# Reordering the engines' work at three places of a two-layer transformer kernel

## The diff under test

- In a batch's last group, steps 14 and 15 compute the ratio of the step before ahead of the low part; step 15's own ratio moves from the end of the steps to behind the result of step 12 in the tail. ScalarE cuts the high part of step 13 between the two exponentials of step 15 and no longer in the tail.
- The last normalisation of batch 0 moves from VectorE to GpSimd, ahead of GpSimd's second group of batch 1. VectorE keeps the reciprocals. One of the two additions of expert results to the second half of the rows moves from unit 6 to before it, behind the result of step 14, and the later parts one unit forward.
- GpSimd's third sum of the weights moves from the start to step 8 of batch 0's first group. The cuts into high and low part move from steps 4 and 9 to 10 and 12, the turns from steps 8, 9, 13 and 14 to 11, 12, 14 and 15.

```diff
-    W2_HIGH, W2_LOW, W2_TURN = (4, 9), (4, 9), (8, 9, 13, 14)
+    W2_SUM, W2_HIGH, W2_LOW, W2_TURN = 8, (10, 12), (10, 12), (11, 12, 14, 15)
...
                     if m == 1 and s < NT:
                         project_out(s, 0)
+                    if last and s == STEPS0 - 1 and m == 1:
+                        high(s - 2)
                     act.wait_ge(nmax_ready[m], STEPS0 * it + s + 1)
...
                     take0(it + 1, n)
-                    if b and not out and n == 9:
-                        for h in range(2):
-                            ln_sqrt(b - 1, 3, h)
+                    if b and not out and n in (7, 9):
+                        ln_sqrt(b - 1, 3, (n - 7) // 2)
                 elif kind == "t":
-                    high(n)
+                    if not last or n > STEPS0 - 3:
+                        high(n)
...
+        def ln_root(b, k, h):
+            dve.wait_ge(ln_sd, 8 * b + 2 * k + h + 1)
+            nc.vector.reciprocal(rstd[:, tile(h, 4)], sd[:, tile(h, 4)]).then_inc(ln_rs, 1)
+
         def layernorm(b, k, h):
-            n = 8 * b + 2 * k + h + 1
-            dve.wait_ge(ln_sd, n)
-            nc.vector.reciprocal(rstd[:, tile(h, 4)], sd[:, tile(h, 4)]).then_inc(ln_rs, 1)
-            dve.wait_ge(ln_rs, n)
+            ln_root(b, k, h)
+            dve.wait_ge(ln_rs, 8 * b + 2 * k + h + 1)
...
                     maxima(s, 0)
+                    ahead = last and s >= STEPS0 - 2
+                    if ahead:
+                        mix(s - 1)
                     if s >= TURN_LAG:
                         low(s - TURN_LAG)
                     if s > NT:
                         project_out(s, 0, "t")
-                    if s >= 1:
+                    if s >= 1 and not ahead:
                         mix(s - 1)
...
-            mix(STEPS0 - 1)
+            if not last:
+                mix(STEPS0 - 1)
...
                     if b and not out and n == 2:
                         add_experts(b - 1, 0, TOP)
-                    elif b and not out and n in (6, 7, 8):
-                        add_experts(b - 1, 1, n - 6)
-                    elif b and not out and n in (10, 11):
-                        layernorm(b - 1, 3, n - 10)
+                    elif b and not out and n in (6, 7):
+                        add_experts(b - 1, 1, n - 5)
+                    elif b and not out and n in (8, 10):
+                        ln_root(b - 1, 3, n // 2 - 4)
...
                 elif kind == "v":
                     output(n)
+                    if b and not out and n == STEPS0 - 2:
+                        add_experts(b - 1, 1, 0)
+                    if last and n == STEPS0 - 4:
+                        mix(STEPS0 - 1)
...
+                if b == 0 and not out and n == W2_SUM:
+                    sum_w2(2 + W2_POOL)
                 if b == 0 and not out and n in W2_LOW:
                     low_w2(W2_LOW.index(n))
...
+        def normalise(b, h):
+            pool.wait_ge(ln_rs, 8 * b + 2 * 3 + h + 1)
+            pool.nop(nofuse=True)
+            for t in range(4 * h, 4 * h + 4):
+                nc.gpsimd.tensor_scalar(X[:, t, 0:HID], X[:, t, 0:HID], mv[:, t, 0:1], rstd[:, t:t + 1], ALU.subtract,
+                                        ALU.mult).then_inc(ln_done, 1)
...
             if b == 0:
-                for n in range(W2_POOL):
+                for n in range(W2_POOL - 1):
                     sum_w2(3 + n)
             attn0_group(b, 0, False, False)
+            if b:
+                for h in range(2):
+                    normalise(b - 1, h)
```

## What the kernel has to compute

```python
p1 = softmax(causal(q[:, :, :, 0] @ k[:, :, :, 0].T * scale))
p2 = softmax(causal(q[:, :, :, 1] @ k[:, :, :, 1].T * scale))
p = p1 - lam * p2                    # 8 heads, q and k of 128, v of 256
o = p @ v
o = o * rsqrt(mean(o * o) + eps) * subln_w * (1 - LAMBDA_INIT)
x = layernorm(x + o @ out_w.T + out_b)
...
hidden = fwht(silu(x @ W1.T) * (x @ W3.T))   # Walsh-Hadamard transform over 1024
x = layernorm(x + hidden @ W2.T)
...
x = layernorm(x + shared_expert(x) + routed_experts(x))   # the last normalisation
```

## Where the time went without the edit

| | |
|---|---|
| median of 3 runs | 1556.15 us (1555.81 to 1556.31) |
| the profiled execution's own time | 1557.1 us |
| its span in the profile | 1555.4 us |
| TensorE busy | 1490.9 us (96%) |
| VectorE busy | 1049.1 us (67%) |
| ScalarE busy | 946.3 us (61%) |
| GpSimd busy | 745.5 us (48%) |
| TensorE's mean granted clock | 0.994 |

### Profiler output for the unedited kernel

How to read it: one execution, slowest core, us unless ns; L and a number is a source line. 1 busy time by engine, 2 the same in 40 slices (tenths; PEclk the granted TensorE clock), 3 DMA queues, 4 the chain that set the end, 5 groups by cost and what they waited for, 6 DMA issues and landing times.

```text
span 1555.4 us, 30896 instructions
## 1 busy us (share of the span) xinstructions
PE 1490.9 (96%) x10366; PEld 1292.2 (83%) x10366; DVE 1049.1 (67%) x2838; ACT 946.3 (61%) x2060; POOL 745.5 (48%) x785
## 2 busy tenths in 40 slices
PE   8999999999999999899999999999999999999996
PEld 7889989899888677688988898998988876667885
DVE  6667666676736888474686776766766478865656
ACT  5767666675544677553667666666664447775453
POOL 3747646575460222453547375655765312234532
PEclk9999999999999999999999999999999999999998
DMA  4110000102120422134220200000022123313143
GB/s 140 35 69 5 15 28 3 40 5 93 52 64 18 78 48 55 32 118 140 99 85 15 82 5 18 27 13 27 5 104 62 43 53 61 53 41 129 59 133 112
DMA packets 48197, 88.03 MB, mean 57 GB/s; under 512 B 9600, under 2 KB 30480, under 8 KB 46928
## 3 DMA queue, kind: packets, MB, share of 16 engines
q1 hardware_dynamic: 43552, 75.28, 16.9%
q0 software_dynamic: 3744, 10.26, 1.9%
q10 hardware_dynamic: 768, 0.79, 0.2%
HBM read 60.18 MB, written 19.76 MB: 51 GB/s over the span
## 4 chain that ended last, share of the span: by engine, by line
PE 77%; DVE 10%; ACT 5%; issue 4%; POOL 2%; DMA 1%; SPq 0%; ACTq 0%; DVEq 0%; POOLq 0%
PE ps L414 19%; PE ps L416 19%; PE ps L415 19%; PE ps L1245 5%; PE ps L1226 4%; PE ps L952 4%; PE ps L1186 3%; PE ps L878 2%; DVE E L1834 2%; ACT PT L1620 2%; DVE PT_l L1818 1%; POOL xs L2491 1%; DVE nmax_part L2083 1%; DVE X L1974 1%; PE ps L842 1%
## 5 line engine op out<-in xcount | busy, mean ns | idle before, releaser
L1456 ACT ACTIVATE E<-E,nmax 128x128 f32<-128x128 f32 (+7 forms) x256 | 198.9, 777 | 123.6 <-DVE nmax L1834 120.9
L2353 POOL TENSOR_SCALAR E<-E,mixc 128x128 f32<-128x128 f32 (+7 forms) x128 | 95.8, 748 | 231.3 <-DVE mixc L1812 230.9
L1620 ACT ACTIVATE PT<-ps 128x512 f32<-128x512 f32 x288 | 154.2, 602 | 56.5 <-PE ps L1226 55.7
L414 PE MATMUL ps<-V_h,PT_h 128*128 128x256 f32 x576 | 165.4, 287 | 4.0 <-DVE O L1823 4.0
L416 PE MATMUL ps<-V_h,PT_l 128*128 128x256 f32 x576 | 162.9, 283 | 0.0
L415 PE MATMUL ps<-V_l,PT_h 128*128 128x256 f32 x576 | 162.8, 283 | 0.0
L1834 DVE CUSTOM_DVE_ANT_1 E<-ps,causal 128x768 f32<-128x768 f32 (+3 forms) x128 | 130.6, 1020 | 33.2 <-PE ps L416 31.9
L414 PE MATMUL ps<-K_h,Q_h 128*128 128x512 f32 (+3 forms) x384 | 141.1, 367 | 1.5 <-DVE Q_l L1756 1.1
L2413 POOL TENSOR_SCALAR_AFFINE_SELECT PT<-PT 128x256 f32<-128x256 f32 (+1 forms) x140 | 49.9, 362 | 180.4 <-ACT PT L1620 179.3
L416 PE MATMUL ps<-K_h,Q_l 128*128 128x512 f32 (+3 forms) x384 | 133.3, 347 | 0.0
L415 PE MATMUL ps<-K_l,Q_h 128*128 128x512 f32 (+3 forms) x384 | 133.2, 347 | 0.0
(11 more groups left out here) (271 smaller groups left out, 4703.4 us busy)
## 6 DMA issues: line engine op xcount, KB each, us to landing
Wa_raw<-in_wa SPq DMA_DIRECT2D x8, 1024.0 KB, 4.8
Fw_raw<-in_fa SPq DMA_DIRECT2D x32, 256.0 KB, 2.7
E_raw<-in_fe SPq DMA_DIRECT2D x8, 768.0 KB, 7.7
xs<-in_xs SPq DMA_DIRECT2D x2, 2967.0 KB, 12.3
Wa_raw<-in_wo SPq DMA_DIRECT2D x8, 512.0 KB, 3.5
yg<-ys SPq DMA_DIRECT2D x8, 512.0 KB, 5.5
xg<-xs SPq DMA_DIRECT2D x6, 645.0 KB, 8.3
KS<-QK_h SPq DMA_DIRECT2D x56, 64.0 KB
```

The lines of the kernel that those rows point to most:

```text
L414: nc.tensor.matmul(out, a_h, b_h, start=start, stop=False, **kw)
L1456: nc.scalar.activation(e[:, 0:w], e[:, 0:w], ACT.Exp, scale=-1.0, bias=nmax[:, s % 4, m:m + 1], accum_out=lsum[:, s % 4, m:m + 1]).then_in ...
L1620: nc.scalar.activation(PT[:, at:at + HALF], bank1(RING1 + n % RING1), ACT.Exp, scale=SCALE1).then_inc(t_used, 1)
L2353: nc.gpsimd.tensor_scalar(e2, e2, mixc[:, n % 4:n % 4 + 1], 1.0, ALU.mult, ALU.mult).then_inc(mix_scaled, 1)
```

## On the chip

About level: a run takes 0.24% more time than it did.

The changed kernel takes 1559.86 us (median of 26 runs, 1558.31 to 1562.99) against 1556.12 us of the kernel before (26 runs, 1554.37 to 1558.45): ratio 1.0024, with a 95% interval of 1.0018 to 1.0030. It is slower by 3.7 us. The profiled execution took 1558.94 us, its span is 1557.1 us.

The account below looks back on a forecast made before the run. TensorE was taken to bound the kernel, so only its idle spots and slow stretches counted: 3.1 + 3.3 - 2.6 = 3.8 us gained, less some that batch ends give back, for 1552.8 us, between 1549.5 and 1556.0.

Parts of the forecast that it names:

- The batch ends: End of each of two batches: TensorE's waits for GpSimd's mixed scores and VectorE's scaling go, 3.1 us gained in all.
- The first turn waits 4 to 5 us for GpSimd: Batch 0's first group, end of step 11: TensorE waits 4 to 5 us for the weights' low part, behind GpSimd's step 10.
- 0.5 us for a clock drop and ScalarE's fuller step: Batch 0's first group: ScalarE's fuller step 12 or a clock drop may add some 0.5 us to the new wait.
- 2.6 us net for the whole group: Batch 0's first group: idle time won, less the new wait and its additions, makes a net loss of 2.6 us.
- The 2.4 us of idle time: Batch 0's first group: 1.20 us at GpSimd's first mixing and 1.22 us from copies leaving step 9 go.
- Between the batches: Between the batches: work taken from VectorE and an earlier expert part free queries and values in time, about 3.3 us gained.
- The clock dip: Between the batches: the dip following the 1.9 us of idle time was expected to go with it, 1.3 us.
- The other side: New wait over 5 us, clock at half for several us, dip between batches stays: about 1558 us; chance of slower 0.06.

## Review

### Why the prediction was wrong

The kernel was forecast at 1552.8 us, a gain of 3.4 us, and took 1559.86 us, 3.7 us more than before. The main cause of the 3.7 us is the new schedule of the weights in batch 0's first group. Alone on the kernel before, it made it 8.7 us slower (1563.82 against 1555.15 us); taken out of the changed kernel, it left a gain of 3.3 us (1551.84 against 1555.15 us). The first Hadamard turn stands one step behind the cut that makes its low part. GpSimd gets to that low part only behind its mixing of the same step and a cut of other weights, and TensorE stood idle for 4.98 us until 76.82, then worked 5.3 us at half clock. With the third sum and the first cut one step earlier and the turns left alone, the idle time was 0.78 us, no half clock followed, and the kernel was 4.7 us faster than the changed one.

Point by point:

- *The batch ends: two waits of 1.5 us go, in each of two batches, 3.1 us.* Right in mechanism and nearly in size. The two waits went, and each batch's end became 1.8 us shorter (67.5 in place of 69.3 us); with the weights' schedule alone it stayed at 69.3. Which share the earlier ratio has and which the earlier high part was not tested.
- *The first turn waits 4 to 5 us for GpSimd.* Right: 4.98 us. It could be worked out before, since the durations of GpSimd's queue in the trace (1.6, 1.29 and 2.40 us) simply add up from the ratio on. Both ends of the wait came about 1 us earlier than forecast (71.84 to 76.8 in place of 73 to 77.8 us), so the difference held.
- *0.5 us for a clock drop and ScalarE's fuller step, 2.6 us net for the whole group.* This is the step that failed. The net loss of the group was 8.4 us, or 7.7 us from its first scores on (0.75 us arose before them, and also where the schedule was not changed). The clock stood at 0.50 for 5.3 us of work behind the idle stretch, which is 2.65 us. Two more waits of 0.74 and 1.15 us came behind it, the first for VectorE and the second for the second cut's low part. So the term that was put at 0.5 us measured 4.5 us.

  The 2.4 us of idle time that were to be won up to step 10 were too much as well. The two waits of 1.20 and 1.22 us went, but others grew or came in, one of them from 1.13 to 1.60 us: the waits up to there fell from 4.65 to 3.35 us, by 1.3 us. TensorE did come to step 10 2.4 us sooner (67.21 in place of 69.62 us), but 0.9 us of that are two turns of 0.45 us that only moved to a later place. From there on, 6.9 us of waits, 2.65 of clock, 0.9 of moved turns and 0.4 not placed make 10.8 us; less 2.4, 8.4 us. Filling the idle stretch with matmuls that nobody reads kept the clock at 1.00 and brought the group's end forward by 1.9 us, so the clock's part is shown; some of the 2.65 us comes back as a longer wait for VectorE.
- *Between the batches: 1.9 us of idle time and 1.3 us of half clock go, 3.3 us.* Wrong by a term that was never priced. The idle time at its old place did go, but the way into the second group came out only 1.2 us shorter in the changed kernel's trace, and 0.4, 0.3 and 0.2 us in the three other traces that have the normalisation on GpSimd. The prediction counted what VectorE sheds (eight normalisations of 0.34 us) and not what GpSimd takes up: 1.21 us each, 9.66 us in a row, ahead of its first mixing, for which TensorE then waits 2.6 us. With the normalisation back on VectorE, and the weights' schedule too as it was, TensorE waited 1.3 us for VectorE instead, and the way was 1.9 us shorter than before; the time of the kernel (1552.05 against 1551.84 us) did not differ measurably.
- *The clock dip goes with the idle time.* Only in one trace of four. The changed kernel's trace has no dip there, but with the weights' schedule put back the same 2.6 us wait was followed by one (granted clock 0.74 from 886 to 890 us), and so it was with the idle stretch filled (0.57 from 890 to 894 us) and with the first cut one step earlier (0.67 from 887 to 891 us). Idle time was moved, and the dip mostly came with it, so the 1.2 us of the one trace are the lucky case.
- *The other side: a wait over 5 us, half clock, the dip stays, 1558 us.* It named the two mechanisms that did the harm, and the chance of a slower kernel was put at 0.06. The clock should have been in the likeliest case: the trace of before already showed half clock behind 1.9 us of idle time (granted clock 0.58 from 882 to 886 us). With 2.65 in place of 0.5 us for it, and 1.2 in place of 3.3 us between the batches, the sum would have been near zero (3.1 + 1.2 - 4.75).

The Trainium skill says on the page "TensorE: Matmul & The Clock Gate", in Part 1, "What's actually happening", that the clock follows how busy the array has been recently. The traces agree: it fell within an idle stretch of 5 us, and stayed up when that was filled.

Two sizes stay open. 0.4 us of the first group's loss are not placed, nor is the cause of the 0.75 us before its first scores. And with the weights' schedule put back the kernel gained 3.3 us (by the interval 1.6 to 4.5 us), where the trace of the changed kernel had promised 4.8. In the trace of that run 0.8 us of the rest are half clock behind the wait between the batches, and 0.7 us the later start of the first scores.

### What to carry to other kernels

When work moves from a full engine to an emptier one, price it on the engine that receives it, and look at what stands behind it in that engine's queue. When a producer and its consumer are moved closer, add up the producer's queue from the event that releases it: that sum is the new wait. On TensorE a wait can cost more than its length, since the matmuls behind it may run at half clock (5.0 us of waiting cost 2.65 us more here); where the wait cannot be avoided, matmuls that nobody reads held the clock in this case.

### What the hardware showed beside this

- A tensor_scalar of 128x256 float32 on GpSimd took 1.21 us with two per-partition operands (subtract, then multiply), eight times alike. The same shape with one per-partition operand and a constant 1.0 (multiply, multiply) took 0.48 us on GpSimd, and with the two operands 0.41 us on VectorE (0.34 us from one start to the next). The second operand, or the operation, costs a factor of 2.5. These runs do not tell which. After the change, two lines of GpSimd's groups (count, busy time, mean ns of one, idle time before):

```profile
L2387 POOL TENSOR_SCALAR X<-X,mv,rstd 128x256 f32<-128x256 f32 x8 | 9.7, 1213 | 7.1 <-DVE rstd L1728 7.1
L2365 POOL TENSOR_SCALAR E<-E,mixc 128x256 f32<-128x256 f32 x16 | 7.7, 480 | 17.5 <-DVE mixc L1816 17.5
```

- The expert part that the change moved forward now starts while GpSimd cuts the output weights (872.52 to 874.91 us). Its first addition on VectorE took 1.80 us where the others took 0.47 us; before, with GpSimd idle, all took 0.48 us. After the change (minimum, median and maximum in ns):

```profile
L1986 DVE SCALAR_TENSOR_TENSOR X<-yg,share,X x8: 468/472/1796, 873.4 to 878.1; 128x256 f32<-128x256 f32 x8
```

  The Trainium skill, "SBUF — State Buffer", "Who interferes with whom", says that a VectorE instruction with two inputs in SBUF contends with a GpSimd instruction that reads SBUF, and that whoever comes first keeps the other out. The trace agrees: the addition ended some 0.3 us after GpSimd's instruction. It cost TensorE nothing here, which was busy without a break from 866 to 889 us.
- The clock's answer to idle time is not the same in every execution: behind 2.6 us of waiting for GpSimd it stayed at 1.00 in one trace and fell in three others (to 0.57, 0.67 and 0.74 over 4 us), with the same instructions there.
